# An attention and routed-experts layer: expert rows fetched further ahead, constants in two loads, first expert loads inside attention, and extra TensorE products in stage A

## The edit

Rows of tile s + 6 are requested once tile s has been scaled (`y_ready`), behind the weights of tile s + 6; before, rows of tile s + 4 were requested once the result of tile s - 2 was stored. For that VectorE copies the row numbers of a tile into a buffer of their own (`result_at`), which the indirect store reads. A partition now takes two consecutive rows of a 256-row tile (1040 bytes in one piece) where it took two rows 128 apart. The constants come in two loads, the first (identity and the -0.5 column) right behind x of batch 0, the rest after x of batch 2; the router's weights come earlier, the gate product and its copy move from the start to batches 4 and 5 of stage A, and the rotary angles begin one step later. In attention's last batch the value store goes ahead of the mask loads, and the weights of tiles 0 and 1 and the rows of tiles 0 and 1 are loaded between the chunks. In stage A, batches 1 to 12, a product of the identity with the 512 transposed columns is written to a PSUM bank and never read.

```diff
--- before.py
+++ after.py
@@ -67,21 +67,22 @@
 Y_RING = 5
 XROW = MT // P * ROW
 RING = 6
-ROWS_AHEAD = 4
 
 ROUNDS_C = PAIRS // (RING - 1)
 LAST = SLOT_TILES - ROUNDS_C * RING
-assert ROUNDS_C * (RING - 1) == PAIRS and ROWS_AHEAD < LAST < RING
+assert ROUNDS_C * (RING - 1) == PAIRS and LAST < RING
 W_DOWN, W_BUP, W_BDOWN = FF, FF + FB * D, FF + FB * D + FB
 
 
 CONSTS = {}
 _at = 0
-for _name, _width in (("ident", P), ("causal", BLOCKS), ("before", P), ("ones", P), ("pos", S), ("pairmask", 2), ("phase", 1), ("blockdiag", 2 * P), ("slot", SLOT_TILES), ("expert", E),
-                      ("minus_half", 1), ("pad", PT), ("pad_row", PT * PR), ("result", NT)):
+for _name, _width in (("ident", P), ("minus_half", 1), ("causal", BLOCKS), ("before", P), ("ones", P), ("pos", S), ("pairmask", 2), ("phase", 1), ("blockdiag", 2 * P), ("slot", SLOT_TILES), ("expert", E),
+                      ("pad", PT), ("pad_row", PT * PR), ("result", NT)):
     CONSTS[_name] = (_at, _at + _width)
     _at += _width
 NCONST = _at
+
+FIRST_CONSTS = CONSTS["minus_half"][1]
 
 
 def constant_table():
@@ -143,7 +144,8 @@
     kept_v = nc.dram_tensor("kept_v", (NT, P, D), F32, kind="Internal").ap()
     x_t = x.rearrange("b (c p) d -> b p c d", p=P)
     out_t = out.rearrange("b (c p) d -> b p c d", p=P)
-    pairs_t = rows_sorted[0:PAIR_ROWS, :].rearrange("(s c p) d -> s p c d", c=MT // P, p=P)
+
+    pairs_t = rows_sorted[0:PAIR_ROWS, :].rearrange("(s p c) d -> s p c d", c=MT // P, p=P)
     singles_t = rows_sorted[PAIR_ROWS:SLOTS, :].rearrange("(s p) d -> s p d", p=P)
     y_t = y_rows[0:T * K, :].rearrange("(b c p k) d -> b p c (k d)", c=CH, p=P, k=K)
 
@@ -218,6 +220,7 @@
         per_expert = sb("per_expert", [P, 16, E])
         bounds = sb("bounds", [P, 2, 1 + E])
         place = sb("place", [P, NT])
+        result_at = [sb(f"result_at{j}", [P, MT // P], U32) for j in range(RING)]
         pad_terms = sb("pad_terms", [P, PT, 2 * E])
         pad_at = sb("pad_at", [P, PT])
         pos_slot = sb("pos_slot", [P, K, NT], U32)
@@ -255,6 +258,7 @@
         y_got = [big[:, j * S * K:(j + 1) * S * K].rearrange("p (c k d) -> p c k d", k=K, d=D) for j in range(Y_RING)]
 
 
+        first_consts_loaded = sem("first_consts_loaded")
         consts_loaded, theta_loaded, weights_loaded, gates_loaded, count_w_ready = sems(
             "consts_loaded theta_loaded weights_loaded gates_loaded count_w_ready")
         angles_ready, rot_ready, gate_w_done, gate_w_ready = sems("angles_ready rot_ready gate_w_done gate_w_ready")
@@ -334,15 +338,16 @@
                                  ).then_inc(vmask_loaded[c], 16)
 
             load_x(0)
-            sp.dma_start(cst[:], consts).then_inc(consts_loaded, 16)
+            sp.dma_start(cst[:, 0:FIRST_CONSTS], consts[:, 0:FIRST_CONSTS]).then_inc(first_consts_loaded, 16)
+            load_x(1)
+            sp.dma_start(wcat[:, 2 * D:CAT], wv_router[:, D:D + E]).then_inc(router_loaded, 16)
+            load_x(2)
             sp.dma_start(theta_sb[:], theta2).then_inc(theta_loaded, 16)
-            for b in range(1, 3):
+            sp.dma_start(cst[:, FIRST_CONSTS:], consts[:, FIRST_CONSTS:]).then_inc(consts_loaded, 16)
+            for b in range(3, X_RING):
                 load_x(b)
             sp.dma_start(g1t_sb[:], g1t).then_inc(gates_loaded, 16)
             sp.dma_start(g2_sb[:], g2).then_inc(gates_loaded, 16)
-            sp.dma_start(wcat[:, 2 * D:CAT], wv_router[:, D:D + E]).then_inc(router_loaded, 16)
-            for b in range(3, X_RING):
-                load_x(b)
             for dst, src in ((wcat[:, 0:D], wv_router[:, 0:D]), (wqk[:, 0:4:2, :], wq2), (wqk[:, 1:4:2, :], wk2),
                              (wo_sb[:], wo), (norm_sb[:], norm_rows)):
                 sp.dma_start(dst, src).then_inc(weights_loaded, 16)
@@ -370,12 +375,16 @@
             def stage_b(b):
                 last = known(b, B - 1)
                 for c in range(CH):
+                    if last and c < 2:
+                        keep_v(b, c + 2)
                     if not (last and c == CH - 1):
                         load_vmask(b + (c + 1) // CH, (c + 1) % CH)
                     if not (last or known(b, B - 2) and c >= 2):
                         load_xt(b + (c + 6) // CH, (c + 6) % CH)
-                    if not (last and c >= 2):
+                    if not last:
                         keep_v(b + (c + 2) // CH, (c + 2) % CH)
+                    if last:
+                        first_loads(c)
 
             def load_expert(n, j):
 
@@ -383,43 +392,47 @@
                 e = sp.value_load(tile_expert[0:1, bass.ds(tile_at(n, j), 1)], min_val=0, max_val=E - 1)
                 wait(sp, y_biased, s - RING + 1)
                 sp.dma_start(ring_w[j], at(experts, e)).then_inc(expert_loaded[j], 16)
+
+            def load_rows(n, j):
+
+                wait(sp, y_ready, RING * (n - 1) + j + 1)
+                if blocks(n, j) == 1:
+                    sp.dma_start(ring_x[j][:, 0, :], at(singles_t, tile_at(n, j) - PAIRS)).then_inc(rows_loaded[j], 16)
+                else:
+                    sp.dma_start(ring_x[j], at(pairs_t, tile_at(n, j))).then_inc(rows_loaded[j], 16)
+
+            def first_loads(c):
+
+                if c == 0:
+                    sp.wait_ge(tiles_ready, 1)
+                    load_expert(0, 0)
+                if c == 1:
+                    sp.wait_ge(scattered, 16 * (PT + K * NT))
+                    load_rows(0, 0)
+                    load_rows(0, 1)
+                if c == 2:
+                    load_expert(0, 1)
 
             stage_b(0)
             with sp.Fori(1, B - 2) as n:
                 stage_b(n)
             stage_b(B - 2)
             stage_b(B - 1)
-            sp.wait_ge(tiles_ready, 1)
-            for j in range(2):
-                load_expert(0, j)
-
-            sp.wait_ge(scattered, 16 * (PT + K * NT))
-
-            def load_rows(n, j):
-
-                wait(sp, y_stored[j], stored(n, j))
-                if blocks(n, j) == 1:
-                    sp.dma_start(ring_x[j][:, 0, :], at(singles_t, tile_at(n, j) - PAIRS)).then_inc(rows_loaded[j], 16)
-                else:
-                    sp.dma_start(ring_x[j], at(pairs_t, tile_at(n, j))).then_inc(rows_loaded[j], 16)
-
             def load_res(b, to):
 
                 wait(sp, attn_ready, b)
                 sp.dma_start(to, at(x_t, b)).then_inc(x_again, 16)
 
-            for j in range(ROWS_AHEAD):
-                load_rows(0, j)
             for j in range(2, RING):
                 load_expert(0, j)
+                load_rows(0, j)
             sp.wait_ge(gated_ready, NT)
             load_res(0, res_c)
 
             def stage_c(n):
-                for j in range(RING):
-                    load_rows(n + (j + ROWS_AHEAD) // RING, (j + ROWS_AHEAD) % RING)
-                    if not (known(n, ROUNDS_C - 1) and j >= LAST):
-                        load_expert(n + 1, j)
+                for j in range(LAST if known(n, ROUNDS_C - 1) else RING):
+                    load_expert(n + 1, j)
+                    load_rows(n + 1, j)
 
             def stage_c_finish(n):
                 if not known(n, 1):
@@ -429,9 +442,6 @@
             stage_c(0)
             rounds(sp, 1, B + 1, stage_c_finish)
             stage_c(ROUNDS_C - 1)
-            for j in range(ROWS_AHEAD, LAST):
-                load_rows(ROUNDS_C, j)
-
 
             for j in range(RING):
                 sp.wait_ge(y_stored[j], stored(ROUNDS_C, j) + (16 if j < LAST else 0))
@@ -456,7 +466,7 @@
 
         @block.gpsimd
         def _(pool):
-            pool.wait_ge(consts_loaded, 16)
+            pool.wait_ge(first_consts_loaded, 16)
 
             def rsqrt(out, width):
                 return pool.tensor_tensor(out, out, const("minus_half").broadcast_to([P, width]), ALU.pow)
@@ -541,7 +551,7 @@
 
                     pool.tensor_tensor(turn[:, bass.ds(RING * n + j, 1)], const("minus_half"), const("minus_half"), ALU.mult)
                     for c in range(blocks(n, j)):
-                        pool.indirect_dma_start(y_rows, bass.IndirectOffsetOnAxis(ring_x[j][:, c, D:D + 1].bitcast(U32), 0),
+                        pool.indirect_dma_start(y_rows, bass.IndirectOffsetOnAxis(result_at[j][:, c:c + 1], 0),
                                                 ring_y[j][:, c, :], None).then_inc(y_stored[j], 16)
 
             rounds(pool, 0, ROUNDS_C, stage_c)
@@ -564,10 +574,7 @@
 
         @block.tensor
         def _(pe):
-            pe.wait_ge(consts_loaded, 16)
-            pe.wait_ge(gates_loaded, 32)
-
-            pe.matmul(bank[6][:, 0:D], g1t_sb[:], g2_sb[:], start=True, stop=True).then_inc(gate_w_done, 1)
+            pe.wait_ge(first_consts_loaded, 16)
 
             def transpose_rows(b):
                 pe.wait_ge(xn_ready, CH * (b + 1))
@@ -631,6 +638,12 @@
                 if b + 1 < B:
                     transpose_rows(b + 1)
                 router(b)
+                if 1 <= b < 13:
+
```

(17 more changed lines are left out.)

## The program it belongs to

```python
# x: (16, 512, 128); K = 3 of E = 12 experts, hidden width 512; 16 heads of 8
xn = layernorm(x)
# attention: linear (no softmax), causal, per head
q, k, v = split(silu(xn @ Wq)), split(silu(xn @ Wk)), split(xn @ Wv)
q, k = lrpe(q, theta), lrpe(k, theta)        # concat(t cos(ang), t sin(ang)): 8 -> 16 features
energy = einsum('bhnd,bhmd->bhnm', q, k) * tril(ones)
o = merge_heads(einsum('bhnm,bhmd->bhnd', energy, v)) @ Wo
o = layernorm(o * sigmoid(xn @ G1 @ G2)) * gamma + beta
# experts
topw, sel = top_k(xn @ Wg, 3);  topw = softmax(topw)
h = gelu(xn @ Wup[e] + bup[e])               # exact gelu, for each chosen expert e
y = h @ Wdown[e] + bdown[e]
out = x + o + sum_over_chosen(topw * y)
```

## Baseline

| | before |
|---|---|
| median of 3 runs | 838.13 us (837.52 to 845.26) |
| the profiled execution, its own time | 839.01 us |
| span of the profile | 837.2 us |
| PE busy | 732.7 us, 88% |
| DVE / ACT / POOL busy | 467.1 / 369.5 / 480.3 us |
| mean granted TensorE clock | 0.944 |
| DMA | 151.39 MB, mean 181 GB/s |
| loads of expert weights | 113, 578.0 KB each, 4.1 us to land (median) |
| loads of rows | 90 of 130.0 KB, 3.6 us to land (median) |

### Its profile

One profiled execution on the slowest core, in us unless ns is written; L12 is line 12 of the kernel. 1 busy time (PEld: TensorE's weight loads), 2 busy tenths in 40 slices (PEclk: granted clock), 3 DMA queues, 4 the chain that ended last, 5 costly groups with the idle time before them and its releaser, 6 DMA issues.

```text
span 837.2 us, 30407 instructions
## 1 busy us (share of the span) xinstructions
PE 732.7 (88%) x10905; PEld 672.2 (80%) x10905; DVE 467.1 (56%) x1385; ACT 369.5 (44%) x991; POOL 480.3 (57%) x586
## 2 busy tenths in 40 slices
PE   4994999999999999979899999999999999999400
PEld 3883888988899888868898998998889989989400
DVE  6968566666676666753344444444344444443286
ACT  4773454554455445533344444443444444444200
POOL 5423777787768777507565555555555555555400
PEclk9966899999999999988999999999999999999855
DMA  7531333333333333335777777877777878777499
GB/s 219 176 104 35 101 90 91 99 84 91 95 89 76 97 93 98 85 104 211 244 244 233 242 241 235 241 241 233 233 247 229 265 224 256 244 243 232 136 378 355
DMA packets 149859, 151.39 MB, mean 181 GB/s; under 512 B 50560, under 2 KB 126608, under 8 KB 149824
## 3 DMA queue, kind: packets, MB, share of 16 engines
q1 hardware_dynamic: 136896, 123.78, 49.8%
q0 software_dynamic: 12928, 27.17, 9.1%
HBM read 111.15 MB, written 39.73 MB: 180 GB/s over the span
## 4 chain that ended last, share of the span: by engine, by line
PE 43%; DMA 28%; SPq 9%; issue 7%; DVE 6%; POOL 4%; ACT 1%; POOLq 0%; DVEq 0%; ACTq 0%
PE bank L731 9%; DMA y_rows<-route_buf 9%; DMA route_buf<-rows_sorted 8%; DMA kept_v<-v_sb 6%; SPq L332 5%; PE bank L720 5%; PE e_banks L607 5%; PE e_banks L720 5%; PE bank L592 4%; DMA big<-y_rows 4%; PE bank L678 3%; PE bank L597 2%; PE bank L685 2%; PE bank L673 2%; PE e_banks L709 2%
## 5 line engine op out<-in xcount | busy, mean ns | idle before, releaser
L544 POOL DMA_INDIRECT y_rows<-route_buf x203 | 198.4, 978 | 59.1 <-issue 59.0
L531 POOL DMA_INDIRECT rows_sorted<-big,pos_slot x192 | 188.9, 984 | 61.3 <-issue 60.5
L731 PEld LDWEIGHTS bank<-ring_w_all,energy_sb 128*128 128x128 f32 x1624 | 197.2, 192 | 4.7
L731 PE MATMUL bank<-ring_w_all,energy_sb 128*128 128x128 f32 x1624 | 199.6, 275 | 0.0
L1206 DVE TENSOR_TENSOR route_buf<-bank,ring_w_all 128x256 f32<-128x256 f32 (+1 forms) x113 | 44.9, 398 | 213.8 <-PE bank L731 213.8
L879 ACT ACTIVATE energy_sb<-e_banks,ring_w_all 128x256 f32<-128x256 f32 (+1 forms) x228 | 93.8, 465 | 131.4 <-PE e_banks L720 130.2
L1074 DVE TENSOR_TENSOR energy_sb<-e_banks,cst 128x640 f32<-128x640 f32 x128 | 99.6, 820 | 55.5 <-PE e_banks L607 54.3
L879 ACT ACTIVATE energy_sb<-bank,ring_w_all 128x256 f32<-128x256 f32 (+1 forms) x224 | 83.0, 433 | 101.6 <-PE bank L720 100.8
L720 PE MATMUL e_banks<-silu,ring_w_all 128*128 128x256 f32 (+1 forms) x456 | 107.4, 379 | 0.0
L542 POOL TENSOR_TENSOR turn<-cst 128x1 f32 (+1 forms) x113 | 35.0, 310 | 103.9 <-DVE route_buf L1211 103.4
L720 PE MATMUL bank<-silu,ring_w_all 128*128 128x256 f32 (+1 forms) x448 | 89.9, 344 | 0.0
(11 more groups left out here) (130 smaller groups left out, 891.6 us busy)
## 6 DMA issues: line engine op xcount, KB each, us to landing
ring_w_all<-experts SPq DMA_DIRECT2D x113, 578.0 KB, 4.1
big<-y_rows SPq DMA_DIRECT2D x16, 768.0 KB, 8.2
route_buf<-rows_sorted SPq DMA_DIRECT2D x90, 130.0 KB, 3.6
ring_w_all<-x SPq DMA_DIRECT2D x16, 256.0 KB, 3.0
kept_T<-ring_w_all SPq DMA_DIRECT2D x16, 256.0 KB, 2.1
xt<-kept_T SPq DMA_DIRECT2D x64, 64.0 KB
kept_v<-v_sb SPq DMA_DIRECT2D x64, 64.0 KB
vmask<-kept_v SPq DMA_DIRECT2D x256, 16.0 KB
```

Of the source, the lines that this page charges most:

```text
L531: pool.indirect_dma_start(rows_sorted, bass.IndirectOffsetOnAxis(pos_slot[:, k, t:t + 1], 0), big_rows[:, t, :], None).then_inc(scattered, 16)
L544: pool.indirect_dma_start(y_rows, bass.IndirectOffsetOnAxis(ring_x[j][:, c, D:D + 1].bitcast(U32), 0), ring_y[j][:, c, :], None).then_inc( ...
L731: mm = pe.matmul(bank[6 + j % 2][:, c * D:(c + 1) * D], hid[j % 2][:, f, c * P:(c + 1) * P], ring_w[j][:, W_DOWN + f * D:W_DOWN + (f + 1) ...
```

## A guess before measuring

The prediction took TensorE to set the pace in the expert stage, standing still only where rows have not landed. Its terms, 14.5 + 5.5 + 2 + 2 = 24 us off 838, gave 814 us, range 806 to 824 us.

## Timing with the edit

Change in run time: -3.9%.

| | before | after |
|---|---|---|
| median | 838.3 us (4 runs, 837.52 to 845.26) | 805.95 us (4 runs, 803.26 to 815.03) |
| span of the profile | 837.2 us | 803.8 us |
| PE busy | 732.7 us, 88% | 721.6 us, 90% |
| mean granted TensorE clock | 0.944 | 0.959 |

The changed kernel is faster: the ratio is 0.9605, with a 95% interval of 0.9559 to 0.9651.

What follows compares the result with a forecast made beforehand.

Steps and rivals of the forecast that it cites:

- The term for the expert stage: Expert stage, 400 to 780 us: requesting rows earlier removes 14.5 of 16.1 us of TensorE waits before the row transposes.
- the two terms around attention's last batch: Attention's last batch: earlier first loads take 5.5 of 6.9 us; granted clock staying up from 360 to 380 us, about 2 us.
- Rows six tiles ahead, and no longer behind the store: Expert stage: rows requested six tiles ahead, not behind an earlier result's store; waits of at most 2.1 us should vanish.
- First loads in attention's last batch: Attention's last batch: first rows and expert loaded inside it, value store ahead of mask loads, take 5.5 of 6.9 us.
- the clock around 360 to 380 us: 360 to 380 us: granted clock averages 0.78; with no gap there it should stay up, worth about 2 us.
- The forecast counted the wait for masked values as mostly removed: Attention's last batch: TensorE's 1.9 us wait for masked values, within the 6.9 us of which 5.5 us should go.
- Stage A: Stage A: twelve products keep TensorE's clock up and shorten the stretch from 50 to 67 us; 2 us gained, less sure.
- constants arriving later cost nothing: Stage A: constants arriving later cost nothing, since statistics of the second batch are done meanwhile.
- The strongest way to no gain: Stage A: clock stays low, products take 20 us of a busy TensorE and eat stage C's gain; about 836 us.
- The copy on VectorE: VectorE: the extra copy is small and hidden.

## Review

### Why the prediction missed

The forecast was 814 us, 24 us faster, with a range down to 806; the measured time is 805.95 us, 32 us faster. The direction held, and so did the mechanism in the main: TensorE stood still for rows in the expert stage, and these waits went. The term for the expert stage was sized too low by 12.1 us (14.5 against 26.6), and the two terms around attention's last batch too high by 3.5 us together (7.5 against 4.0).

**Main cause.** Stage C is taken from its first to its last down product, 402.1 us before and 375.5 us after. In the kernel before, the load of rows into a buffer waited until that buffer's previous result had been stored in HBM. From the end of a tile's down product to new rows in its buffer that made a loop of 10.1 us in one of the cases that stopped TensorE, and of 9.5 us by the median landing times (an estimate), against a slack of three tiles, 9.3 to 11.2 us (an estimate from the durations of a tile), and TensorE stood still 25 times in stage C. In that case 6.7 of the 10.1 us lay between the scaled result and its landing. With the wait moved to the computed result, TensorE has no wait left there. Putting this wait alone back into the changed kernel gave a stage C of 403.8 us and a kernel of 836.36 us; taking it alone out of the kernel before gave a stage C of 377.1 us.

**The term for rows in stage C (the step that failed).** The forecast took the booked waits for the whole cost of the stops, and counted 14.5 of 16.1 us of waits between 400 and 780 us. The stage gave 26.6 us. The waits of the whole stage, 17.4 us, did vanish. The rest was busy time: before, 384.5 us for the same matmuls that take 375.8 us without stops, so 8.7 us in 25 stops, 0.35 us each. With the wait put back it was 383.6 us, 7.8 us in 25 stops, 0.31 us each. The chain of the kernel before shows most of it. Behind a wait, the pair of row transposes, the up product and the down product of a tile take 0.43 + 1.78 + 1.78 = 3.99 us; in an unbroken stream they take 0.22 + 1.73 + 1.78 = 3.73 us, 0.26 us less:

```profile
449.93 0.12 issue
450.05 0.43 PE e_banks L709 x2
450.49 1.78 PE bank L720 x8
452.27 1.78 PE bank L731 x16
454.05 0.22 PE e_banks L709 x2
454.27 1.73 PE e_banks L720 x8
```

The remaining 0.05 to 0.09 us of a stop are not accounted for. The Trainium skill, "TensorE: Matmul & The Clock Gate", section "Step-by-step: what each phase is for", says that the drain of one matmul overlaps the fill of the next, and that an isolated one cannot hide it. That agrees with the 0.43 and 0.22 us of the transposes here. "Perfetto Trace Analysis" of the Trainium skill, section "Tensor Engine Instruction (MATMUL, LD_WEIGHTS)", adds that the end time of a matmul is estimated and not observed, so a pause can sit in what reads as busy. The 8.7 us here fit that. The stage could have been sized ahead another way: 90 tiles of 3.73 us and 23 of 1.89 us are 379 us (an estimate from the durations of unbroken tiles), against 402, so some 23 us.

**"Rows six tiles ahead, and no longer behind the store".** The forecast named both halves, and only the second removes the waits: with the store's wait put back and rows still six tiles ahead in the queue, there were 25 waits again. With the store's wait alone taken out, rows four tiles ahead, two short waits of 0.9 us together were left and stage C took 377.1 us, so the order and the layout are worth 1.6 us at most.

**First loads in attention's last batch.** Forecast 5.5 us, and 2 us for the clock around 360 to 380 us. The hand-over (attention's last masking to the first down product) got 4.0 us shorter in all, with the clock of that window at 0.91 after 0.78. With the old order of that batch it was 14.6 us after 11.8 us; two other kernels with the new order had 12.7 and 13.2 us, and 1.6 and 2.3 us of waiting for the first rows, so of the 4.0 us only 1.4 to 2.8 us are shown to come from the order. The forecast counted the wait for masked values as mostly removed; it went from 1.9 to 2.1 us, and why it stays is open.

**Stage A.** Forecast 2 us gained, measured 2.4 us, but as a difference of two larger parts, so the match is partly luck. The products gained 5.1 us: from 54 to 62 us the clock is at 1.00 with them and at 0.50 in the changed kernel without them. The forecast said that constants arriving later cost nothing, and that was wrong: the statistics of the second batch were done by 5.7 us, but VectorE then stood still for 3.9 us until the constants landed, and the first router group started 1.6 us later than before. Without the products the new stage A ended 2.7 us later than the old; the other 1.1 us are open, and the clock is a candidate: in the old kernel router groups ran at the higher level from 40 us (0.81 us each), in the new one without the products the first short group came at 49.8 us.

**The strongest way to no gain** was a clock that stays low in stage A. It did not come. The first products took 1.90 us each in the chain, but from 29 us on they take about 0.94 us, start to next start:

```profile
29.01 1.10 PE L643 MATMUL bank<-ring_w_all,cst 128*128 128x512 f32 x2
29.95 0.60 PE L583 MATMUL e_banks<-cst,big 128*128 128x128 f32 x4
```

(the changed kernel.) The median router record fell from 367 to 259 ns, and is 367 ns again without the products.

**The copy on VectorE** was said to be hidden, and was: the 113 copies of row numbers take 187 ns each in the mean, and TensorE has no idle time in stage C.

### What to carry to other kernels

When a load waits for the store of its buffer's last contents, follow the loop round once (result, issue, store landed, load landed) and compare it with the slack that the ring gives, at the shortest tiles of the round; a few bytes copied aside can free the buffer several microseconds sooner. Size a stage bound by TensorE as tiles times the unbroken time of a tile, against its length, and not by the sum of its waits: here that gives 379 us, and the stage came to 375.5 us. A change made of several parts should be added up by stage: here one wait, taken out alone, made stage C 25.0 us shorter, of 33.4 us for the whole change, and in stage A a gain of 5.1 us hid a loss of 2.7 us.

### What the runs showed of the hardware

- A stop of TensorE cost 0.31 to 0.35 us beyond the wait that the profile books (8.7 us in 25 stops, and 7.8 us in 25).
- In the kernel before, one indirect store of a 256-row result took 6.7 us from the scaled result to landed, of which 4.6 us lie behind the issue; the load of rows into the same buffer took 2.3 us from there. Over all stores the time from issue to landing was 2.3 to 5.5 us, 2.7 in the median.
- The granted clock reads 1.00 over the first 38 us in the profiles of the kernel before, the changed one and the one without products. The durations tell another story: the router group of a batch takes 1.51 to 1.53 us there in the kernel before and in the one without products, as it does where the column reads 0.50 (1.53 us at 59.8 us), and 0.81 us at 40.5 us. In the changed kernel it takes 1.51 us up to 24 us and 1.18 us at 28 us.
- Stage B took 302 to 303 us in three profiles and 307 to 309 us in three others, with its code the same but for the last batch. Between 90 and 350 us TensorE's waits for masked values were 0.8 to 1.8 us in the former and 4.1 to 5.1 us in the latter, in 2 to 4 places and in 5 to 10. Why these loads landed late in some profiles stays open.
